# A graph network on one core: more target blocks whose edges are gathered instead of multiplied, and the gathered rows of two layers as bf16 planes

## The chip, the cores and the metric

The kernel runs on one core of one Trainium2 chip. The metric is the device time of one launch in microseconds; lower is better. Of the kernel before there are three timed runs and one profiled execution.

## The reference

6250 nodes with 128 features and 106250 directed edges (50000 in both directions and a loop at each node), edge features of 64, and edge weights. Four parts follow each other, each added to x and layer-normalised.

```python
x = _layernorm(x + _L0_gnn_ref(x, edge_index, edge_attr_64, ...))   # message MLP per edge, sum by target, GRU cell
x = _layernorm(x + _L1_gnn_ref(x, edge_index, W, bias, 6250))        # edges of both directions
x = _layernorm(x + _L2_gnn_ref(x, edge_index, W, b, prelu_w))        # edges as given, PReLU
x = _layernorm(x + _L3_gnn_ref(x, edge_index, edge_weight, ...))     # three weighted graph convolutions
...
# a graph convolution, up to order and bias:
msg = m[src] * norm[:, None]
out = jax.ops.segment_sum(msg, dst, num_segments=n_nodes)
```

The edges come sorted by target (`dst`). In what follows l1 is the second part, l2 the third, and l3a (128 to 256 features), l3b (256 to 256, and then to 128) and l3c the three convolutions of the fourth.

## The kernel before

**Sums over edges as matrix products.** The nodes are padded to 49 blocks of 128 (`NB`). A segment sum over all edges is a product of the features with a dense matrix of edge counts (`counts_fwd`, `counts_rev`, bf16) or of edge weights (`weights_fwd`, fp32), 6272 x 6272, which a *building stage* writes to HBM first. That stage goes through the 49 target blocks (`u`). For each it makes one-hots on VectorE (`one_hots`), multiplies them on TensorE (`blocks`), and ScalarE moves the results out of PSUM. For blocks below `NARROW = LOWS[0]` it makes the reverse counts alone (`light` blocks below); for the others also the forward counts and the weights, for which it multiplies the one-hots of the target by three bf16 parts of the weights (L590) and uses them in L771. Beside this run 208 *events* of the first part of the network (`message_sum`, L598 and L602, `add_sums`): four gathers by GpSimd of 128 rows each from `p_table` (L859), the products of the edge features, and the message sum. A fixed map (`at_place`) spreads them evenly over places: 7 for a light block, 13 for a full one. A stage of left-over edges and the GRU stage (seven chunks of seven blocks) follow.

**A layer.** `layer` is called five times, for l1, l2, l3a, l3b, l3c. Targets are taken in groups of `GB` = 4 blocks (13 groups, the last, group 12, of one block); the sources in 7 chunks of 7 blocks. `chunk` waits for the matrix of one group and chunk (`mat`, a DMA of SP, `slots` buffers) and multiplies it: for each source block one matmul of 512 columns, three for the bf16 planes of l1 and l2 (the fp32 features are split into three bf16 planes, exact with integer counts), one fp32 matmul (two passes in the trace) in l3a and l3c, two of them in l3b, whose features are 256 wide (`K` = 2). In l1 VectorE adds the forward and the reverse matrix first (`add_rev`, L1603).

**Low blocks.** The forward matrix isn't used, nor built, for the lowest target blocks: `LOWS` = 12 of them, in l3b (`lows` = 1) 20. As the edges are sorted by target, theirs are the first of the list. They are summed in *steps* of 4 x 128 edges: GpSimd gathers 4 x 128 rows of the layer's table from HBM into a ring of `RL` = 4 steps (3 in l3b) (L1344), VectorE makes one-hots of the target in a window of 64 (`low_hots`, L1572, times the weight in the l3 layers), TensorE multiplies rows and one-hots (`half_step`, L1380), VectorE adds the 64 columns to `acc` at an address read from a table (`add_sums`, L1585). There are `PER_GROUP * (n // GB - 1) + LATE_BY` steps: 52 for 12 blocks, 86 for 20. `beside` spreads them over the chunks after group 12's. In l1 the low groups still have a product, with the reverse matrix alone, after the others; in the other layers they have none.

**Tasks.** For each group a task ends the work: `own_part` adds the loop edges in PSUM, `take` (VectorE) adds the sums and, for a low group, `acc`; `conv` multiplies by the layer's weights, `finish` (VectorE) does bias and activation; in l3b `turn` transposes (L1446), ScalarE copies, `widths` multiplies again and `finish_wide` ends it; in the others `finish_norm` normalises; ScalarE stores the rows to the next layer's table. `at_task` tells at which chunk a task's pieces stand: a group's task begins at the second chunk (`FIRST` = 1) of the next group's product, a low group's at the fourth (`SECOND` = 3) of one of the last products. Every engine works through its list in that order. TensorE's list for a chunk is the product, then the steps, then the pieces; VectorE's is `add_rev`, `take`, the steps, `finish`.

```python
                        for p in range(len(products) + 1):
                            for ch in range(CHKS):
                                if p < len(products):
                                    chunk(p, ch)
...
                                if p < dense:
                                    for j in beside[p * CHKS + ch]:
                                        half_step(j)
```

## Time and profile before

| What | us |
|---|---|
| median of 3 runs (lowest, highest) | 5009.47 (5003.21, 5020.10) |
| the profiled execution, its own time | 5027.82 |
| its span, first to last instruction | 5026.0 |
| building stage, 12 light blocks | 265 |
| building stage, 37 full blocks | 1331 |
| GRU stage | 200 |
| l1: ten groups with both directions / three with the reverse one | 486 / 121 |
| l2 | 388 |
| l3a | 510 |
| l3b | 1003 |
| l3c | 483 |

Busy time over the span: TensorE 85%, its weight loads 58%, VectorE 52%, GpSimd 48%, ScalarE 20%. A busy TensorE isn't one at its peak, as matmuls are pipelined and their ends modelled. PEclk in the rows below is the clock that TensorE was granted, as a share of 2.4 GHz (the lower level, 1.2 GHz, is 0.5). A share of DMA is the mean over the core's 16 DMA engines. The stretches of the table were set by the first instructions of each stage.

### The profile page before, as it was taken

Reading aid. Unit: us, or ns where it says so; the run is one execution under the profiler, and the core shown is the slowest. Engines: PE = TensorE matmul, PEld = TensorE weight load, DVE = VectorE, ACT = ScalarE, POOL = GpSimd, SP = SyncE. Lnnn points to the kernel's source line nnn. Section 1 sums busy time; section 2 is a strip of 40 time slices with the busy share of each in tenths; the row PEclk is TensorE's granted clock in tenths of the full one; section 3 lists DMA queues with packets and bytes.
Section 4 is the critical chain, followed back from the end, with each engine's and each line's share of the span. In section 5 each row is a group of like instructions: output and inputs, shape, how many; then the busy total and the mean of one; then the engine's idle time right before and its main releaser. Section 6 shows DMA issues by size and latency. Waiting matters only on the chain. (4 is left out here: it accounts for less than half of the span.)

```text
span 5026.0 us, 76610 instructions
## 1 busy us (share of the span) xinstructions
PE 4260.3 (85%) x29343; PEld 2921.4 (58%) x29343; DVE 2617.9 (52%) x4972; ACT 987.3 (20%) x1919; POOL 2429.0 (48%) x2021
## 2 busy tenths in 40 slices
PE   3788999988998533588889997999899999998999
PEld 2667888878887523344445554555555555555554
DVE  5988989999989858455532352223111111111223
ACT  0335556655656412000000000000000000000000
POOL 3667878777888000356405643542244333313552
PEclk6778989999989766789899998999999999999999
DMA  4446777777777420789856767887444444437887
GB/s 153 119 125 208 238 223 235 236 234 227 239 234 239 142 79 26 222 284 311 286 163 210 220 204 246 309 300 279 145 165 168 147 151 143 148 120 249 310 302 249
DMA packets 624562, 1041.41 MB, mean 207 GB/s; under 512 B 87668, under 2 KB 419296, under 8 KB 623816
## 3 DMA queue, kind: packets, MB, share of 16 engines
q1 hardware_dynamic: 509244, 842.78, 48.9%
q0 software_dynamic: 70000, 154.79, 10.9%
q10 hardware_dynamic: 44956, 38.95, 2.5%
q8 instruction: 235, 3.85, 0.3%
q14 instruction: 127, 1.04, 0.1%
HBM read 743.43 MB, written 292.80 MB: 206 GB/s over the span
## 5 line engine op out<-in xcount | busy, mean ns | idle before, releaser
L859 POOL DMA_INDIRECT x<-p_table,src_i x832 | 1214.7, 1460 | 423.4 <-issue 221.3
L1406 PE MATMUL po_l3b<-mat_l3b,rows_b 128*128 128x512 f32 (+1 forms) x1568 | 639.3, 566 | 19.2 <-DMA mat_l3b<-weights_fwd 18.3
L1344 POOL DMA_INDIRECT rows_b<-x_table,low_src x416 | 455.7, 1095 | 324.3 <-PE pa_l L1380 193.7
L1344 POOL DMA_INDIRECT rows_a<-h_table,low_src x344 | 334.9, 974 | 549.7 <-PE pl_l3b L1380 451.9
L841 ACT CAST st_cnt<-ps_mat 128x512 bf16<-128x512 f32 x925 | 495.3, 591 | 509.8 <-PE ps_deg L756 463.4
L1406 PEld LDWEIGHTS po_l3b<-mat_l3b,rows_b 128*128 128x128 f32 x1568 | 289.4, 197 | 336.5 <-issue 316.4
L1406 PE MATMUL po_l3a<-mat_l3a,rows_a 128*128 128x512 f32 (+1 forms) x980 | 408.4, 571 | 23.7 <-DMA mat_l3a<-weights_fwd 22.9
L771 PE MATMUL ps_mat<-rows_a,hot_s 128*128 128x128 bf16 x5439 | 416.2, 230 | 9.9
L1406 PE MATMUL po_l3c<-mat_l3c,rows_a 128*128 128x512 f32 (+1 forms) x980 | 407.5, 571 | 14.5 <-DMA mat_l3c<-weights_fwd 13.7
L590 DVE TENSOR_TENSOR rows_a<-rows_a,slots 128x1792 bf16<-128x1792 bf16 (+1 forms) x222 | 410.7, 1885 | 1.6
L1585 DVE TENSOR_TENSOR acc_l3b<-acc_l3b,pl_l3b 128x128 f32 x86 | 24.8, 289 | 705.3 <-PE pl_l3b L1380 705.3
L1406 PE MATMUL po_l<-mat_l,rows_a 128*128 128x512 bf16 (+1 forms) x1470 | 330.3, 386 | 59.3 <-DVE mat_l L1603 58.4
L751 PE MATMUL ps_mat<-rows_a,hot_s 128*128 128x128 bf16 x1813 | 290.2, 226 | 102.1 <-DVE rows_a L590 76.1
L771 PEld LDWEIGHTS ps_mat<-rows_a,hot_s 128*128 128x128 bf16 x5439 | 337.4, 103 | 52.1 <-ACT st_wt L846 39.2
L754 PE MATMUL ps_mat<-hot_s,rows_a 128*128 128x256 bf16 x1225 | 327.6, 282 | 0.0
L1406 PE MATMUL po_l<-mat_l,rows_b 128*128 128x512 bf16 (+1 forms) x1470 | 309.3, 370 | 19.0 <-DMA mat_l<-counts_fwd 18.2
L752 PE MATMUL ps_deg<-slots,hot_s 128*128 128x1 bf16 x2401 | 292.4, 169 | 36.2 <-issue 20.4
L1344 POOL DMA_INDIRECT rows_a<-x_table,low_src x208 | 210.0, 1010 | 217.6 <-PE pa_l3a L1380 163.2
L1521 ACT COPY yt_l3b<-pc_l3b 128x512 f32<-128x512 f32 (+1 forms) x26 | 13.3, 564 | 1495.0 <-PE pc_l3b L1446 893.6
L1344 POOL DMA_INDIRECT rows_a<-m_table,low_src x208 | 206.4, 992 | 200.5 <-PE pa_l3c L1380 146.9
L1406 PEld LDWEIGHTS po_l3a<-mat_l3a,rows_a 128*128 128x128 f32 x980 | 180.6, 197 | 210.8 <-issue 186.4
L1406 PEld LDWEIGHTS po_l3c<-mat_l3c,rows_a 128*128 128x128 f32 x980 | 179.3, 197 | 200.1 <-issue 185.7
(393 smaller groups left out, 7011.7 us busy)
## 6 DMA issues: line engine op xcount, KB each, us to landing
weights_fwd<-st_wt SPq DMA_DIRECT2D x444, 256.0 KB
mat_l<-counts_fwd SPq DMA_DIRECT2D x126, 896.0 KB
mat_l3a<-weights_fwd SPq DMA_DIRECT2D x63, 1792.0 KB
mat_l3c<-weights_fwd SPq DMA_DIRECT2D x63, 1792.0 KB
mat_l3b<-weights_fwd SPq DMA_DIRECT2D x49, 1792.0 KB
counts_rev<-st_cnt SPq DMA_DIRECT2D x588, 128.0 KB
rev_l<-counts_rev SPq DMA_DIRECT2D x84, 896.0 KB
counts_fwd<-st_cnt SPq DMA_DIRECT2D x444, 128.0 KB
```

What stands on the lines that cost most here:

```text
L590: V.tensor_tensor(hot_w[:, h, v, 0:n, :], hot_d[:, h, 0:n, :], per_row(slots[:, u % 2, 2 + v, ks], P), ALU.mult).then_inc(hots_ready, 1)
L751: nc.tensor.matmul(ps_mat[:, b, q * P:(q + 1) * P], half, rows, start=True, stop=True)
L752: nc.tensor.matmul(ps_deg[:, 2 * k + q:2 * k + q + 1], half, slots[:, u % 2, NV, k:k + 1], start=False, stop=False)
L754: nc.tensor.matmul(ps_mat[:, b, rev_at:rev_at + len(halves) * P], rows, hot_s[:, h, j0 + j, 0:len(halves) * P], start=True, stop=True)
L771: mm = nc.tensor.matmul(ps_mat[:, f % 3, (2 * j + q) * P:(2 * j + q + 1) * P], half, hot_w[:, h, v, j0 + j, :], start=(v == 0), stop=(v == 2))
L841: nc.scalar.copy(st_cnt[:, q, :, j * 2 * P:j * 2 * P + n_col], ps_mat[:, f % 3, :].rearrange("p (d c) -> p d c", d=2)[:, :, 0:n_col]).then ...
L859: pool.indirect_dma_start(ring[:, j % RING, t * FD:(t + 1) * FD], None, p_table, bass.IndirectOffsetOnAxis(src_i[:, j * TH + t:j * TH + t ...
L1344: pool.indirect_dma_start(ring[:, j % RL, t, :], None, table, bass.IndirectOffsetOnAxis(low_src[:, j * TH + t:j * TH + t + 1].bitcast(U32), 0)
L1406: mm = nc.tensor.matmul(po[:, p % 2, k, 0:nb * P].rearrange("p (d c) -> p d c", c=P), rows[:, s, k * P:(k + 1) * P], cols, start=(s == 0 a ...
L1521: cp = nc.scalar.copy(y_t[:, k, 0:nb * P], pc[:, 0, k * GB * P:(k * GB + nb) * P])
L1585: V.tensor_tensor(to, to, pa[:, j % pas, 0:K * W].rearrange("p (k c) -> p k c", c=W), ALU.add).then_inc(added, 1)
```

## The change

`LOWS` goes from (12, 20) to (16, 24): blocks 12 to 15 are light in the building stage, all layers but l3b take 16 low blocks (69 steps), l3b 24 (103 steps). The forward product has one group less in each layer (l1: nine with both directions and four with the reverse one). With it come:

- `x_table0` and `x_table1`, which l1 and l2 gather from, hold rows of three bf16 planes (768 bytes) instead of 128 fp32 (512 bytes); the planes lie side by side for each block in SBUF (`planes_of`, `triples_of`), and the GRU stage and l1 store them from there, so after the last plane is made. Their steps multiply three bf16 planes by a bf16 one-hot (12 matmuls where fp32 had 8 passes). The l3 layers keep fp32 rows and weighted one-hots; `hot` gets room of its own.
- In l3b `acc` is a ring of 16 blocks (`LAP`), and `take` clears what it has read.
- Low tasks begin at the fourth or sixth chunk (`LATER`) of the first product by which their steps are done, instead of one in each of the last products; one list of starts (`starts`) now drives every engine. `finish` stands a chunk earlier in l3a.
- `half_step` stands between a chunk's source blocks instead of behind the chunk: one step after four blocks, two after three and five, three after two, four and six.
- `sums` and `y2` have one buffer instead of two in some layers; ScalarE's stores stand at the fifth chunk of a task.

```diff
-LOWS = (12, 20)
+LOWS = (16, 24)
+
+LAP = 4 * GB * P
...
-        tables = [nc.dram_tensor(f"x_table{i}", [NP, FD], F32).ap() for i in range(3)]
+
+        tables = [nc.dram_tensor(f"x_table{i}", [NP, 3 * FD], BF16).ap() for i in range(2)]
+        tables += [nc.dram_tensor("x_table2", [NP, FD], F32).ap()]
...
+            return rows[:, 0:3 * NP // 2].bitcast(BF16).rearrange("p (b q f) -> p q b f", q=3, b=NB)
+
+        def triples_of(rows):
+
+            return rows[:, 0:3 * NP // 2].bitcast(BF16).rearrange("p (b c) -> p b c", b=NB)
...
+                            chain.step(V.tensor_scalar(low_first[q][:], first_i[:, 0:low_steps[q]], LAP - 1, None,
+                                                       ALU.bitwise_and))
...
-                            sp.dma_start(tables[0].rearrange("(b p) f -> p b f", p=P)[:, js, :], y2[:, ch % 2]
+                            sp.dma_start(tables[0].rearrange("(b p) c -> p b c", p=P)[:, js, :], triples[:, js, :]
...
-                        V.tensor_tensor(y, xc, per_row(dis1[:, js], FD), ALU.mult).then_inc(rows_ready, 1)
-                        dve.wait_ge(rows_ready, ch + 1)
+                        chain.step(V.tensor_tensor(y, xc, per_row(dis1[:, js], FD), ALU.mult))
...
+                        V.tensor_copy(planes[:, 2, js, :], rest).then_inc(rows_ready, 1)
+                        dve.wait_ge(rows_ready, ch + 1)
...
+            RDT, row_n = (F32, wide) if exact else (BF16, 3 * P)
...
-            along = {}
-            if not both:
-                for q in low_groups:
...
-            FIRST, SECOND = 1, 3
...
+            FIRST, LATER = 1, (3, 5)
...
-            usable = sum(weights) - (0 if both else (CHKS - SECOND + 1) * weights[-1])
+            usable = sum(weights) - (0 if both else (CHKS - LATER[0] + 1) * weights[-1])
...
+            span = LAP if lows == 1 else low_n * P
+            begun = [((p + 1) * CHKS + FIRST, g) for p, g in enumerate(products)]
+            if not both:
+                free = [p * CHKS + at for p in range(1, len(products) + 1) for at in LATER]
+                for q in low_groups:
+                    at = next(n for n in free if sum(len(js) for js in beside[:n]) >= min(low_js, PER_GROUP * q + LATE_BY))
+                    free = [n for n in free if n > at]
+                    begun.append((at, q))
+            begun.sort()
+            tasks, starts = [g for _, g in begun], [n for n, _ in begun]
...
+            ENDS = starts[-1] + 5
...
+            FINISH = 1 if kind in ("hidden", "hidden2") else 2
...
+                once = 1 if exact else 2
+                sums = sb(f"sums_{name}", [P, once, K, GB * P], F32, c)
...
+                ys = 1 if kind in ("hidden", "hidden2") else 2
+                y2 = sb(f"y_{name}", [P, ys, GB, Fo], F32, c)
...
+                acc = sb(f"acc_{name}", [P, K, span + W], F32, c)
+                room = spare[:, 0:RL * TH * wide] if exact else spare[:, 0:RL * TH * row_n // 2].bitcast(BF16)
+                ring = room.rearrange("p (q t f) -> p q t f", q=RL, t=TH)
+                hot = sb(f"hot_{name}", [P, HL, TH, W], RDT, c)
...
+                def at_task(n):
+
+                    return [(f, n - at) for f, at in enumerate(starts) if 0 <= n - at < 5]
...
-                                    mm = nc.tensor.matmul(pa[:, j % pas, k * W:(k + 1) * W],
-                                                          ring[:, j % RL, t, k * P:(k + 1) * P], hot[:, j % HL, t, :],
-                                                          start=(t == 0), stop=(t == TH - 1))
+                                    for v in [k] if exact else range(3):
+                                        rows = ring[:, j % RL, t, v * P:(v + 1) * P]
+                                        mm = nc.tensor.matmul(pa[:, j % pas, k * W:(k + 1) * W], rows, hot[:, j % HL, t, :],
+                                                              start=(t == 0 and (exact or v == 0)),
+                                                              stop=(t == TH - 1 and (exact or v == 2)))
...
+
+                            steps = steps_at(n)
+                            after = [((i + 1) * CHK) // (len(steps) + 1) for i in range(len(steps))]
...
+                                if j == CHK - 1:
+                                    mm.then_inc(chunk_used, 1)
+                                for i, at in zip(steps, after):
+                                    if at == j:
+                                        half_step(i)
...
-                            for ch in range(CHKS):
-                                if p < len(products):
-                                    chunk(p, ch)
-                                if p == 0 and ch == EARLY - 1:
-                                    rest()
-                                if p < dense:
-                                    for j in beside[p * CHKS + ch]:
-                                        half_step(j)
-                                for f, piece in at_task(p, ch):
...
+                        for n in range(ENDS):
+                            p, ch = divmod(n, CHKS)
+                            if n == EARLY - 1:
+                                rest()
                             if p < len(products):
-                                own_part(with_products[p + 1][0], p % 2, False)
+                                chunk(n)
+                            for f, piece in at_task(n):
...
+                            for f, at in enumerate(starts):
+                                if at == n + 1 and at % CHKS in LATER:
+                                    own_part(f, (p - 1) % 2, True)
+                            if p < len(products) and ch == CHKS - 1:
+                                own_part(starts.index(n + 1 + FIRST), p % 2, False)
...
+                                act.dma_start(table_out.rearrange("(b p) c -> p b c", p=P)[:, js, :], stored[:, js, :]
...
+                                if piece == 4:
+                                    store(f)
...
-                                mark = V.tensor_tensor(s, s, acc[:, :, g * GB * P:(g * GB + nb) * P], ALU.add)
+                                at = g * GB * P % span
+                                mark = V.tensor_tensor(s, s, acc[:, :, at:at + nb * P], ALU.add)
                             mark.then_inc(taken, 1)
+                            if is_low(g) and lows == 1 and (g + 1) * GB < low_n:
+
+                                dve.wait_ge(taken, f + 1)
+                                dve.wait_ge(added, sum(len(js) for js in beside[:starts[f]]))
+                                end = at + nb * P
+                                if end == span:
+                                    chain.step(V.tensor_tensor(acc[:, :, 0:W], acc[:, :, 0:W], acc[:, :, span:], ALU.add))
+                                    end += W
+                                chain.step(V.memset(acc[:, :, at:end], 0.0))
...
-                            y = y2[:, f % 2, 0:nb]
...
+                            y = y2[:, f % ys, 0:nb]
+                            if f and kind == "hidden":
+                                dve.wait_ge(rows_ready, f)
...
-                            V.tensor_tensor(y, xc, per_row(dis_out[:, js], FD), ALU.mult).then_inc(rows_ready, 1)
-                            dve.wait_ge(rows_ready, f + 1)
+                            chain.step(V.tensor_tensor(y, xc, per_row(dis_out[:, js], FD), ALU.mult))
...
-                            chain.step(V.tensor_copy(made[:, 2, js, :], t))
+                            V.tensor_copy(made[:, 2, js, :], t).then_inc(rows_ready, 1)
+                            dve.wait_ge(rows_ready, f + 1)
...
+                        own_rows(0)
+                        for n in range(ENDS):
+
+                            if n + 2 < dense * CHKS and both:
+                                add_rev(n + 2)
+                            if n == EARLY - 1:
+                                rest()
+                            for f, piece in at_task(n):
+                                if piece == 0:
+                                    p = n // CHKS
+                                    take(f, (p - 1) % 2)
+                                    if f + 1 < TASKS:
+                                        own_rows(f + 1)
+                            for j in steps_at(n):
+                                if j + HL - 1 < low_js:
+                                    low_hots(j + HL - 1)
+                                add_sums(j)
+                            for f, piece in at_task(n):
+                                if piece == FINISH:
+                                    finish(f)
+                                if two and piece == 2:
+                                    finish_wide(f)
+                                if piece == 3 and kind in ("relu", "prelu", "last"):
+                                    finish_norm(f)
```

## Rows read from the trace of the kernel before

**Rows 1.** Stretches: start:end, us, busy us (instructions), TensorE clock, DMA share, GB/s.

```profile
122.00:387.00 265.00, 206.80 (x2146) 171.57 (x2144) 237.77 (x609) 96.79 (x186) 169.77 (x121) 0.77 0.40 119
387.00:1718.00 1331.00, 1203.73 (x15185) 1082.08 (x15185) 1199.85 (x2318) 798.05 (x1584) 1006.05 (x680) 0.91 0.72 231
...
2072.80:2521.30 448.50, 379.19 (x1877) 206.64 (x1878) 241.62 (x342) 7.20 (x18) 234.63 (x194) 0.91 0.90 295
...
2642.00:3030.00 388.00, 368.72 (x2088) 215.38 (x2088) 144.34 (x319) 10.53 (x26) 206.72 (x209) 0.97 0.66 206
3030.00:3540.00 510.00, 478.93 (x1598) 261.76 (x1598) 124.28 (x242) 0.00 (x0) 210.94 (x209) 0.97 0.79 280
3540.00:4543.00 1003.00, 921.79 (x3638) 569.23 (x3638) 170.23 (x345) 13.33 (x26) 335.88 (x345) 0.94 0.44 148
4543.00:5026.00 483.00, 459.96 (x1549) 246.65 (x1549) 135.82 (x319) 10.53 (x26) 207.35 (x209) 0.97 0.82 288
```

The busy times stand in the order TensorE, its weight loads, VectorE, ScalarE, GpSimd.

**Rows 2.** Groups by line, building stage: busy us, mean ns | idle before, releaser.

```profile
L771 PE MATMUL ps_mat<-rows_a,hot_s 128*128 128x128 bf16 x5439 | 416.2, 230 | 9.9
L590 DVE TENSOR_TENSOR rows_a<-rows_a,slots 128x1792 bf16<-128x1792 bf16 (+1 forms) x222 | 410.7, 1885 | 1.6
L751 PE MATMUL ps_mat<-rows_a,hot_s 128*128 128x128 bf16 x1813 | 290.2, 226 | 102.1 <-DVE rows_a L590 76.1 <-ACT st_cnt L841 23.4 <-DVE hot_s L580 1.7
...
L602 DVE TENSOR_TENSOR x<-pm,x 128x512 f32<-128x512 f32 x208 | 141.6, 681 | 1.2 <-PE pm L781 1.2
...
L598 DVE TENSOR_TENSOR hot<-iota_row,local 128x256 f32<-128x256 f32 x208 | 86.6, 416 | 0.7
```

**Rows 3.** Waits of GpSimd, 387 to 1718 us: us in total, times, longest.

```profile
POOL x L859 <- issue: 178.0, 578, 0.6
POOL x L859 <- DVE x L602: 75.9, 102, 7.6
```

**Rows 4.** Stretches of one group's product, L1406 alone: l1 twice, l2, l3a.

```profile
2171.20:2221.40 50.20, 34.33 (x147) 14.76 (x147) 0.90 0.90 298
2521.30:2557.20 35.90, 32.40 (x147) 14.21 (x148) 1.00 0.55 169
2705.10:2743.70 38.60, 32.70 (x147) 14.41 (x147) 1.00 0.71 221
3165.00:3215.00 50.00, 43.26 (x98) 18.20 (x99) 1.00 0.85 305
```

**Rows 5.** Gathers and their waits, 2072.8 to 2521.3, l2's, l3b's; ns min/median/max.

```profile
L1344 POOL DMA_INDIRECT rows_b<-x_table,low_src x194: 939/947/2757, 2071.1 to 2503.6; - x194
...
POOL rows_b L1344 <- PE pa_l L1380: 142.0, 24, 14.6
...
L1344 POOL DMA_INDIRECT rows_b<-x_table,low_src x208: 941/947/1346, 2652.3 to 2974.3; - x104
...
POOL rows_b L1344 <- PE pa_l L1380: 51.7, 20, 6.2
...
L1344 POOL DMA_INDIRECT rows_a<-h_table,low_src x344: 942/949/1807, 3552.4 to 4431.9; - x172
```

**Rows 6.** TensorE in order of time in l2, and all its step matmuls.

```profile
2693.50 4.70 PE L1406 MATMUL po_l<-mat_l,rows_b 128*128 128x512 bf16 x21
2698.03 1.00 PE L1380 MATMUL pa_l<-rows_b 128*128 128x64 f32 x8
2698.87 4.70 PE L1406 MATMUL po_l<-mat_l,rows_b 128*128 128x512 bf16 x21
...
L1380 PE MATMUL pa_l<-rows_b x416: 219/275/275, 2676.3 to 2991.7; 128*128 128x64 f32 x139
```

**Rows 7.** Waits of TensorE in l3b, 3540 to 4543 us.

```profile
PE pc_l3b L1446 <- DVE y_l3b L1636: 38.2, 11, 3.7
PE pl_l3b L1380 <- DVE acc_l3b L1585: 27.0, 42, 0.6
```

**Rows 8.** TensorE in order of time in l3b: start us, us, what, idle before.

```profile
3880.04 1.89 PE L1380 MATMUL pl_l3b<-hot_l3b,rows_a 128*128 128x64 f32 x16
...
3888.83 1.97 PE L1446 MATMUL pc_l3b<-ident,y_l3b 128*128 128x128 f32 x8 [3.67 <-DVE y_l3b L1636]
```

**Rows 9.** DMA issues of the GRU stage: times, KB each, median us to landing.

```profile
x_table<-y_gru SPq DMA_DIRECT2D x7, 448.0 KB, 3.0
```

170 lines of the change are left out of this document (65 added, 105 removed).

## The prediction

> **What bounds the kernel now.** The page comes first: TensorE is busy 85% of the span, but that is an average over stages with different limits. So I had the busy time of each engine in one stretch for each stage, and looked in each for what has no room left [rows 1]. The building stage has two paces: 12 light blocks take 265 us (22.1 each), 37 full ones 1331 us (36.0 each); in the full ones TensorE and VectorE are both about 90% busy. In l1 the DMA engines are 90% busy while its first groups run; in l2, l3a and l3c TensorE is busy nearly all the time; in l3b it is 92% busy at a mean granted clock of 0.94. Then I read single groups of target blocks [rows 4], the gathers [rows 5], the pace of a chunk [rows 6] and the waits of the wide layer [rows 7, 8].
>
> The profiled execution took 5027.8 us (span 5026.0); the median of the three timed runs is 5009.5, 18 lower. The sum is made against 5027.8, and that difference is carried over unchanged.
>
> **Building stage.** Blocks 12 to 15 become light. A full block has 6 weighted one-hot products that a light one lacks (222 = 37 x 6, 1.885 us each [rows 2]): 4 x 11.3 = 45 us less on VectorE. TensorE loses more, (416.2 + 290.2)/37 = 19 us a block, 76 in all [rows 2], so VectorE is the one to count. A second working, by pace: 4 x (36.0 - 22.1) = 56 us; but the message events are spread evenly over places, 7 in a light and 13 in a full block. The places fall from 565 to 541 (214 slots lie over them), so each full block gets 5.14 events where it had 4.92. An event costs VectorE 0.68 + 0.42 us [rows 2] and two small adds, by estimate 1.3 in all: 33 x 0.22 x 1.3 and the light blocks' share make 11 us given back, and 45 is left. The two agree: **-45**. GpSimd has 20% idle there; it takes (1006.05 + 178.0)/680 = 1.74 us a gather [rows 1, 3], 6.96 an event. Its 75.9 us of waiting [rows 3] must cover 33 x 0.22 x 6.96 = 50 more: it fits, barely. Bounds -35 (the gathers push back) and -56 (nothing given back).
>
> **GRU and the end of l1.** The store follows the last bf16 plane where it ran beside the plane arithmetic; it lands 3.0 us after its issue [rows 9]. Only the last store of each stage shows, +3 each; the others lie under the next chunk's work. Bounds 0 and +5.
>
> **Layer l1.** It had 10 both-ways groups and 3 with the reverse product alone; it gets 9 and 4. A both-ways group takes 50.2 us at a DMA share of 0.90 and 298 GB/s, so 15.0 MB; a reverse-only one 35.9 us [rows 4]. Of the 15.0 MB, 12.85 are matrices (2 x 49 x 128 x 512 x 2 bytes), 1.5 gathers (6 steps of 512 rows of 512 bytes), the rest the small loads and the store. Afterwards 69 steps stand in 8 full groups, 8.6 in each, with 768-byte rows: 3.4 MB, 16.9 in all with the larger store. As DMA is what is full, I price by bytes: 8 x 16.9/0.298 = 454 us where 448.5 stood [rows 1], +5. The fourth reverse-only group adds 35.9, the last store 3: **+44**. The lower bound is a group that stays at its pace with TensorE's 3.1 more steps: 8 x (50.2 + 2.6) = 422, so +13. GpSimd, outside its 142.0 us of waiting, took (448.5 - 142.0)/194 = 1.58 us a gather [rows 1, 5]; 276 gathers need 436 us, under 454; a tenth dearer they need 480, the upper bound of +70.
> The Trainium skill (SBUF — State Buffer, SBUF: two separate sides) says that a VectorE operation in a two-port mode locks GpSimd out of the port through which it writes descriptors. By that rule the 0.3 us that l1's gathers take above the others' 1.25 belong to the big bf16 adds, of which 7 in 70 go, and the 276 gathers would need about 402 us instead of 436; GpSimd is under the DMA's 454 by either.
>
> **Layer l2** is where I expect the bound to move. A group less is 32.4 us [rows 4]. A step costs TensorE 2698.87 - 2698.03 = 0.84 us [rows 6], so 17 more give back 14. Each step's 8 fp32 passes become 12 bf16 ones with weights of their own; the nearest row is the 128-column bf16 matmul, 416.2 us/5439 = 77 ns [rows 2], so 0.92 us for 12 (64 columns can only be less): no difference. That would be -18 if TensorE kept the pace. But GpSimd: 208 gathers from 2652.3 to 2974.3, less 51.7 us of waiting for TensorE [rows 5], are 1.305 us each, of which the instruction is 0.947. 276 of them need 360 us without any wait, to 3012.5, and the last step is done some 3 us later, at 3015.5. Now the last one ends at 2992 [rows 6], and the layer at 3030 [rows 1], 38 us on, in both orders the same five chunks without steps and the last task. So 3015.5 + 38 + 1 = 3054.5: **+24**. Bounds -18, and +38 with gathers at 1.35. A row's width does not matter to a gather's instruction, 0.947 us at 512 bytes and 0.949 at 1024 [rows 5]. Behind TensorE's new waits for gathered rows stand the chunk's remaining products and `own_part`; VectorE waits along for each step's sums, with 144 us of work in 388 [rows 1].
> The Trainium skill (DMA: Bandwidth & Descriptors, anatomy of one DMA on the GpSimd path) calls descriptor generation small: many can be sent before the cost shows. By that the gathers would not set l2's pace, and the first rival below would hold; this trace's 0.947 us a gather speaks against it.
>
> **Layers l3a and l3c.** A group less is 43.3 us [rows 4], 17 steps give back 14: -29. The gathers ask for 276 x 1.31 = 362 us (1.01 busy [rows 1] and 0.30 between), where 8 groups of some 53 less five chunks leave 394: covered. In l3a `finish` moves to a task's second chunk, so the low task's `conv` no longer meets a `pc` that is not yet read: -6 by estimate. **-35 and -29**, bounds -20 and -38 each.
>
> **Layer l3b** goes from 20 to 24 low blocks. A group of two halves less is 2 x 43.3 = 87. 17 more steps of 16 passes, 1.89 us each with overlap [rows 8], taken as 1.8: +31. The steps no longer stand in pairs at a chunk's end, where the second waits for VectorE's add: 27.0 us in 42 waits [rows 7] go. The transposes wait 38.2 us for VectorE's `finish` [rows 7], 3.67 at a time [rows 8]; it begins when the last step is added. With 3 steps in a chunk the last has one block of seven behind it (1.77 us): half goes, -19. Each such wait has lowered the clock for a while (0.94 here, 0.97 in l3a [rows 1]); I count nothing for that. Clearing the ring of `acc` is a microsecond of VectorE a low task, beside TensorE's chunk; VectorE is 17% busy here. **-102**. Bounds -56 (no wait goes) and -130 (the clock comes back too).
>
> **Sum.** -45 + 3 + 44 + 24 - 35 - 102 - 29 = -140: 5027.8 becomes 4888, and the median of 5009.5 becomes **4870**.
>
> **Rivals.** *The gathers don't set l2's pace*: -18 for +24, 4828. For it: gathers that need not wait might close their gaps of 0.3 us. Against: the gaps stand where nothing is waited for. 0.10.
> *l1 is not full of DMA but held by one bubble in each group*, and a group stays at 50.2 us: 402 where I have 454, 4818. For it: two directions and two buffers make it wait. Against: 0.90 holds over a whole group [rows 4]. 0.10.
> *Steps in mid-chunk stall the products* when their rows are late: 1 us in half of the layers' 310 later steps: 4870 + 155 x 0.5 = 4947. Against: rings of 4 steps, 3 in l3b. 0.08.
> *A row of three planes costs GpSimd more than a row of one*: this one ends on the other side. l2 pays 276 us for each us, l1 the same after 18 us of slack; it decides from 0.29 us a gather, where l2 has 1.305. Were each plane a piece of its own and the gather twice as long, l2 would pay 360 and l1 418: 5650. Against: rows of double width cost nothing more [rows 5]. For it: no gather in this trace has rows of 768 bytes. 0.06.
> The forecast itself: 0.66.
>
> **How the numbers follow.** The half bounds together (root of the squares of 10, 28, 28, 9, 9, 37) are some 57 us. The second rival lies within that below, the third just above: 4810 to 4940. Less than 0.3% (15 us) can't be told from no change here. All cases but the last lie 60 us or more below 5009, the last, at small prices, also near it: faster 0.92, within 0.3% 0.03, slower 0.05.
>
> **What the changed profile would show.** The building stage ends about 45 us earlier. In l1 the 9 groups last as long as the 10 did, at a DMA share of 0.9, then four stretches of 36 us. In l2 the gathers follow each other with hardly a wait for TensorE, and TensorE waits for gathered rows. l3a and l3c have 8 full groups of some 53 us. In l3b the steps' waits for VectorE are gone and those of the transposes halved. I am wrong if gathers get longer than 1.5 us, if l1's groups stay at 50 us, or if TensorE waits in mid-chunk in the fp32 layers.

## The result: 4800.4 us, 211 us less than before

The changed kernel takes 4800.4 us (median of 8 runs, 4793.66 to 4811.48) where the kernel before takes 5011.77 (8 runs, 5002.56 to 5032.39): ratio 0.9575, 95% interval 0.9556 to 0.9594. The forecast was 4870, in a range of 4810 to 4940; the time lies just under the range. The profiled execution of the changed kernel has a span of 4794.5 us and takes 4796.3, close to its median; that of the kernel before is 16 us above its own.

The stretches of the changed kernel answer to [rows 1] (start:end, us, busy us of TensorE, its weight loads, VectorE, ScalarE and GpSimd, then TensorE's granted clock, DMA share, GB/s): 12 blocks of the building stage, four that have become light, the 33 full ones, l1's both-ways groups, l1's reverse-only groups, l2, l3a, l3b, l3c.

```profile
122.00:387.00 265.00, 210.71 (x2189) 179.13 (x2186) 234.42 (x610) 97.78 (x188) 173.24 (x127) 0.77 0.42 121
387.00:473.00 86.00, 72.07 (x704) 59.63 (x705) 77.21 (x202) 31.08 (x59) 56.36 (x42) 0.72 0.43 122
473.00:1650.00 1177.00, 1060.72 (x13670) 953.72 (x13668) 1082.86 (x2093) 714.17 (x1423) 934.92 (x632) 0.94 0.75 236
...
2008.00:2438.70 430.70, 325.72 (x2127) 164.26 (x2128) 224.98 (x347) 6.36 (x16) 307.39 (x260) 0.88 0.93 307
2438.70:2600.70 162.00, 137.43 (x662) 65.45 (x660) 59.34 (x107) 4.17 (x10) 0.00 (x0) 0.95 0.56 172
2600.70:3013.40 412.70, 335.62 (x2355) 179.92 (x2355) 155.76 (x357) 10.53 (x26) 273.67 (x277) 0.92 0.67 212
3013.40:3490.90 477.50, 451.72 (x1637) 258.10 (x1637) 142.54 (x290) 0.00 (x0) 276.41 (x277) 0.97 0.81 281
3490.90:4337.80 846.90, 819.04 (x3714) 525.75 (x3714) 194.12 (x407) 13.31 (x26) 400.99 (x413) 0.99 0.51 171
4337.80:4794.00 456.20, 434.20 (x1587) 243.71 (x1587) 151.28 (x368) 10.53 (x26) 273.33 (x277) 0.97 0.82 285
```

With one rule for the boundaries in every trace (from a stage's first matmul to the next one's), this is where the time went; the last columns are the kernels run below (their medians come from three sessions on three chips, in which the kernel before took 5021.85 us for `e1` to `e4`, 5022.99 for `e5` to `e8` and 5014.42 for `e9` to `e12`):

```
us        before  after  diff  forecast | e1    e2    e3    e4    e5    e6    e7    e8    e9    e10
building   1708   1639   -69    -45     | 1702  1696  1650  1696  1640  1642  1635  1647  1650  1650
GRU         230    230     0     +3     |  230   229   230   231   231   231   230   231   226   228
l1          606    629   +23    +44     |  614   605   627   633   629   609   603   631   614   609
l2          391    413   +22    +24     |  387   390   415   366   341   411   410   412   412   412
l3a         506    478   -28    -35     |  499   504   475   503   476   477   480   477   476   475
l3b        1005    847  -158   -102     |  897   955  1030   897   850   852  1002   811   847   808
l3c         479    457   -22    -29     |  479   478   456   485   458   456   453   457   459   457
median     5012   4800  -211   -140     | 4910  4972  4973  4913  4724  4780  4935  4773  4776  4742
```

The building stage varies from kernel to kernel: 1696 to 1710 in the five traces with 12 light blocks, 1635 to 1650 in the eight with 16. Their means, 1702 and 1644, are 58 us apart; the profile of the kernel before was a high one. With -58 the stages add up to -221, against -211 in the medians.

In l3b the transposes are nearly the only work for which TensorE still waits for VectorE (view: waits of TensorE; us in total, times, longest), which answers to [rows 7]:

```profile
PE pc_l3b L1480 <- DVE y_l3b L1685: 11.8, 10, 3.3
```

### The profile page after: what moved, and what is told of

It is laid out like the page before. It is cut to its first block and busy times, and to the rows that moved or that the text cites. A ratio compares the mean times of both kernels' runs of the same rounds, so it can differ in the third digit from the quotient of the medians.

```text
span 4794.5 us, 77608 instructions
## 1 busy us (share of the span) xinstructions
PE 3982.7 (83%) x29391; PEld 2746.1 (57%) x29391; DVE 2637.8 (55%) x5171; ACT 935.4 (20%) x1819; POOL 2754.3 (57%) x2361
## 5 line engine op out<-in xcount | busy, mean ns | idle before, releaser
L1368 POOL DMA_INDIRECT rows_b<-x_table,low_src x552 | 595.3, 1078 | 210.7 <-issue 165.0
L1368 POOL DMA_INDIRECT rows_a<-h_table,low_src x412 | 400.0, 971 | 331.2 <-PE pl_l3b L1407 196.2
L1436 PE MATMUL po_l3b<-mat_l3b,rows_b 128*128 128x512 f32 (+1 forms) x1372 | 560.8, 555 | 18.6 <-DMA mat_l3b<-weights_fwd 17.5
L853 ACT CAST st_cnt<-ps_mat 128x512 bf16<-128x512 f32 (+1 forms) x825 | 440.8, 590 | 443.4 <-PE ps_deg L768 397.8
L1436 PEld LDWEIGHTS po_l3b<-mat_l3b,rows_b 128*128 128x128 f32 x1372 | 239.3, 194 | 236.5 <-issue 216.9
L783 PE MATMUL ps_mat<-rows_a,hot_s 128*128 128x128 bf16 x4851 | 362.6, 227 | 8.5
L1368 POOL DMA_INDIRECT rows_a<-x_table,low_src x276 | 275.5, 998 | 132.0 <-issue 83.5
L1368 POOL DMA_INDIRECT rows_a<-m_table,low_src x276 | 272.4, 987 | 121.0 <-issue 86.4
L763 PE MATMUL ps_mat<-rows_a,hot_s 128*128 128x128 bf16 x1617 | 255.9, 224 | 85.3 <-DVE rows_a L598 65.8
L783 PEld LDWEIGHTS ps_mat<-rows_a,hot_s 128*128 128x128 bf16 x4851 | 292.8, 102 | 45.6 <-ACT st_wt L858 35.7
L793 PE MATMUL pm<-w1eT,rows_a 65*128 65x128 f32 x1664 | 254.2, 300 | 25.0 <-DVE x L610 24.9
```

What stands on the lines that cost most here:

```text
L763: nc.tensor.matmul(ps_mat[:, b, q * P:(q + 1) * P], half, rows, start=True, stop=True)
L783: mm = nc.tensor.matmul(ps_mat[:, f % 3, (2 * j + q) * P:(2 * j + q + 1) * P], half, hot_w[:, h, v, j0 + j, :], start=(v == 0), stop=(v == 2))
L793: mm = nc.tensor.matmul(pm[:, j % 2, t * FD:(t + 1) * FD], edge[:, i % 2, (h * TH + t) * P:(h * TH + t + 1) * P], w1eT[:], start=True, sto ...
L853: nc.scalar.copy(st_cnt[:, q, :, j * 2 * P:j * 2 * P + n_col], ps_mat[:, f % 3, :].rearrange("p (d c) -> p d c", d=2)[:, :, 0:n_col]).then ...
L1368: pool.indirect_dma_start(ring[:, j % RL, t, :], None, table, bass.IndirectOffsetOnAxis(low_src[:, j * TH + t:j * TH + t + 1].bitcast(U32), 0)
L1436: mm = nc.tensor.matmul(po[:, p % 2, k, 0:nb * P].rearrange("p (d c) -> p d c", c=P), rows[:, s, k * P:(k + 1) * P], cols, start=(s == 0 a ...
```

## The experiments

Each was run beside the kernel before on the same chip; a ratio is to that kernel.

### The order of the wide layer, alone

`e1`, the kernel before with its steps inside the chunk:

```diff
...
                             for j in range(CHK):
...
+                                for i, at in zip(steps, after):
+                                    if at == j:
+                                        half_step(i)
...
-                                if p < dense:
-                                    for j in beside[p * CHKS + ch]:
-                                        half_step(j)
```

> The kernel before with one thing of the change: half_step stands between the source blocks of a chunk, sizes and all else as before. Theory (clock): in l3b the 27 us of the steps' waits go, and with 2 steps a chunk the last has two of seven blocks behind it, so the transposes' 38 us of waits fall under 5; with them goes most of the 133 us that l3b spends at the lower clock, worth some 45 us: l3b from 1005 to about 895, the whole 5012 to about 4900. Rival (waits alone, the clock is worth nothing): l3b about 942, the whole about 4948. Second rival (l3b's surplus comes from the new sizes and the places of the tasks): l3b 980 or more. In both theories the other layers move by less than 10 us.

Measured: 4910.37 us, ratio 0.9783 (0.9764 to 0.9802). Its l3b, as a stretch and in its waits:

```profile
3533.30:4429.80 896.50, 874.22 (x3638) 533.76 (x3638) 171.61 (x351) 13.32 (x26) 335.57 (x345) 0.99 0.50 166
```

```profile
PE pc_l3b L1452 <- DVE y_l3b L1639: 5.0, 10, 3.3
```

l3b loses 108 us without a change of size. 60 are waits: the 27.0 of the steps, and 33 of the transposes' 38.2 [rows 7]. The other 48 stand in the busy time: 3638 matmuls take 921.79 us before [rows 1] and 874.22 here, at a granted clock of 0.94 and 0.99. The same kernel's l1 is 8 us longer than before, an unasked-for result that returns below.

`e2`, the kernel before with l3b's `turn` and what follows it one chunk later, so that only the transposes' waits go:

```diff
-                                    if two and piece == 1:
-                                        turn(f)
                                     if two and piece == 2:
+                                        turn(f)
+                                    if two and piece == 3:
                                         widths(f)
...
-                                    if two and piece == 2:
+                                    if two and piece == 3:
                                         finish_wide(f)
```

> The kernel before with the transposes of l3b (and what follows them) one chunk later, so that TensorE doesn't wait for finish; the steps stay in pairs behind the chunk. Theory (clock): 38 us of waits go and the lower clock with them, about 40 more: l3b from 1005 to about 925. Rival (waits alone): about 967. If the clock fell for the steps' short waits of 0.6 us, it stays low and l3b is about 967 as well, but with PEclk still 0.94.

Measured: 4971.61 us, ratio 0.991 (0.9893 to 0.9926).

```profile
3526.70:4481.60 954.90, 900.95 (x3638) 552.03 (x3638) 170.44 (x351) 13.32 (x26) 335.31 (x345) 0.96 0.46 156
```

```profile
PE pl_l3b L1380 <- DVE acc_l3b L1585: 27.1, 42, 0.6
...
PE pc_l3b L1437 <- ACT yt_l3b L1521: 6.3, 5, 1.3
PE pc_l3b L1446 <- DVE y_l3b L1636: 3.3, 1, 3.3
```

-50 for the layer, 955 us, between the 925 of the theory and the 967 of its rival: 35 of waits (38.2 to 3.3), less 6 for new ones behind ScalarE's copy, and 21 of busy time. So less than half of the clock's 48 goes with the eleven waits of up to 3.7 us; the rest stays with the pairs of steps and the forty-two waits of 0.6 us inside them, which are still here.

`e3`, the changed kernel with its steps behind the chunk again:

```diff
-                                for i, at in zip(steps, after):
-                                    if at == j:
-                                        half_step(i)
+                            for i in steps:
+                                half_step(i)
```

> The changed kernel with its steps behind the chunk again. Theory (clock): in l3b some 60 steps wait 0.6 us each for VectorE's add, the transposes wait 3.7 us each again, and the clock falls as in the kernel before: l3b from 847 to about 960, the whole 4800 to about 4915. Rival (waits alone): l3b about 920, the whole about 4875. l2, paced by its gathers, moves by less than 10 us by either.

Measured: 4972.79 us, ratio 0.9903 (0.9886 to 0.992); l3b is 1030 us, 70 above even the theory's 960.

```profile
3498.90:4529.30 1030.40, 932.35 (x3715) 619.83 (x3715) 194.78 (x408) 13.32 (x26) 400.51 (x413) 0.87 0.43 141
```

```profile
PE pl_l3b L1407 <- DVE acc_l3b L1623: 42.9, 66, 1.0
PE pc_l3b L1479 <- DVE y_l3b L1684: 38.0, 11, 3.7
```

TensorE in order of time shows how, here (start, us, what, idle before)

```profile
3910.68 1.90 PE L1407 MATMUL pl_l3b<-hot_l3b,rows_a 128*128 128x64 f32 x16
3913.22 1.97 PE L1407 MATMUL pl_l3b<-hot_l3b,rows_a 128*128 128x64 f32 x16 [0.65 <-DVE acc_l3b L1623]
3915.83 2.76 PE L1407 MATMUL pl_l3b<-hot_l3b,rows_a 128*128 128x64 f32 x16 [0.65 <-DVE acc_l3b L1623]
3922.27 1.97 PE L1479 MATMUL pc_l3b<-ident,y_l3b 128*128 128x128 f32 x8 [3.67 <-DVE y_l3b L1684]
3924.03 3.40 PE L1454 MATMUL po_l3b<-diag_l3b,rows_b 128*128 128x128 f32 x16
```

with the granted clock in two stretches around it (the third number from the end; the columns are those of [rows 1]),

```profile
3910.70:3916.80 6.10, 4.81 (x42) 4.59 (x40) 2.09 (x6) 0.00 (x0) 2.83 (x3) 1.00 0.80 281
3916.80:3927.00 10.20, 6.53 (x31) 6.34 (x31) 3.34 (x4) 1.07 (x2) 7.76 (x9) 0.50 0.44 135
```

and the changed kernel at the same place of a task:

```profile
3835.95 1.90 PE L1407 MATMUL pl_l3b<-hot_l3b,rows_a 128*128 128x64 f32 x16
3837.68 1.94 PE L1436 MATMUL po_l3b<-mat_l3b,rows_b 128*128 128x512 f32 x4
3841.51 1.09 PE L1480 MATMUL pc_l3b<-ident,y_l3b 128*128 128x128 f32 x8 [1.90 <-DVE y_l3b L1685]
3842.44 1.95 PE L1455 MATMUL po_l3b<-diag_l3b,rows_b 128*128 128x128 f32 x16
```

Eight transposes take 1.97 us against 1.09, sixteen own-row matmuls 3.40 against 1.95: with three steps in a row and two waits between them the clock falls, the last step already takes 2.76 for 1.90, and the wait of 3.67 finds it down and leaves it down. The layer stands 183 us above that of the changed kernel: 69 are waits (80.9 against 11.8), 113 busy time for one matmul more (932.35 against 819.04). The lower clock costs more than the waits beside which it falls.

Which of the waits brings it down? In l3b of the kernel before the clock stands at its lower level in 21 stretches, 133 us in all. Eighteen of them begin while the second step of a pair runs or at most 2.2 us after its end; the other three stand in the layer's first chunks and its last task. In ten of the eighteen the transposes' wait follows the pair and the low stretch is mostly longer (up to 10.2 us). `e2`, without those waits, still has eleven low stretches at pairs; `e1`, without pairs, has none between the layer's first chunks and its last task. In `e8` below nine transposes' waits of 1.9 us stand without a pair, and the clock falls right after two of them. So it falls mainly where steps follow each other, and the transposes' wait prolongs it. Whether the 0.6 us between two steps does it or the two blocks of 64-column matmuls side by side, no run separates: every pair has both.

`e4`, the changed kernel with the sizes before, `LOWS = (12, 20)` for `(16, 24)`:

> The changed kernel with LOWS = (12, 20), so everything but the sizes. Theory: of the 211 us some 100 came from the order within the layers (nearly all in l3b) and 110 from the sizes. Building stage +45 to +68, l1 -10 to -25, l2 -20 to -35 (TensorE sets the pace again), l3a and l3c +25 each, l3b +50: the whole about 4910. Rival (the sizes brought nearly all but the 46 us of waits that I had counted): about 4965.

Measured: 4912.94 us, ratio 0.9781 (0.9765 to 0.9797). l3b is 897 us, as in `e1`; the sizes are worth 897 - 847 = 50 there. l1 did not fall by the 10 to 25 us that were expected; at 633 it is 4 above the changed kernel's. l2 falls from 391 to 366. The order alone gave 4 of these 25 us (387 in `e1`); that the rest is the bf16 steps' is read from the trace, as no run has them alone. TensorE in l2 of the changed kernel shows a step between products,

```profile
2710.77 0.51 PE L1407 MATMUL pa_l<-hot_l,rows_b 128*128 128x64 bf16 x12
2711.12 1.46 PE L1436 MATMUL po_l<-mat_l,rows_b 128*128 128x512 bf16 x6
```

and all its step matmuls in l2 (ns min/median/max, first and last start):

```profile
L1407 PE MATMUL pa_l<-hot_l,rows_b x828: 189/193/242, 2627.0 to 2967.8; 128*128 128x64 bf16 x166
```

0.35 us from start to start for twelve matmuls, where the fp32 step of eight took 0.84 [rows 6]. 52 steps by 0.49 are 25 us, enough for the 21 that the order leaves.

### The gathers of l2

`e5`, the changed kernel with half of l2's gathers, its matmuls kept; half of l2's gathered rows are left out of the sums:

```diff
+            GT = 2 if name == "l2" else TH
...
-                            for t in range(TH):
+                            for t in range(GT):
                                 pool.indirect_dma_start(
...
-                            pe.wait_ge(gathered[j % RL], 16 * TH * (j // RL + 1))
+                            pe.wait_ge(gathered[j % RL], 16 * GT * (j // RL + 1))
...
-                                        rows = ring[:, j % RL, t, v * P:(v + 1) * P]
+                                        rows = ring[:, j % RL, t % GT, v * P:(v + 1) * P]
```

> The changed kernel, but in l2 a step gathers two sets of 128 rows instead of four and multiplies each twice: half of l2's gathered rows are left out, TensorE's matmuls stay. Theory (GpSimd's gathers pace l2, at 1.3 us each): l2 falls to TensorE's pace. With the old sizes and the new order it took 366 us; a group less is 32 and 17 steps of 0.43 us (measured there, a chunk with a step 4.9 us and one without 4.5) give back 7, so about 341 instead of 413, and the whole about 4730. Rival (l2 is held by something else, the matrices' DMAs or the tasks): l2 moves by less than 15 us.

Measured: 4724.13 us, ratio 0.9401 (0.9368 to 0.9433); l2 takes 341 us for 413, as the theory of the gathers had it, and the rival (the matrices' DMAs or the tasks, under 15 us) is refuted; TensorE has its 2354 matmuls in both. The waits of the changed kernel in l2 say the same; TensorE waits for rows (put down to "issue"), GpSimd for almost nothing:

```profile
POOL rows_b L1368 <- issue: 82.9, 263, 2.9
...
PE pa_l L1407 <- issue: 49.1, 23, 3.8
...
POOL rows_b L1368 <- PE pa_l L1407: 4.0, 13, 0.3
```

and of `e5`:

```profile
POOL rows_b L1369 <- PE pa_l L1408: 109.2, 46, 11.1
```

### The width of the rows, and l1

`e6`, the changed kernel with 512 of each row's 768 bytes gathered in l1 and l2 (the third plane is zero, and the rows are others of the table, so the sums leave out their parts):

```diff
+            GW = wide if exact else 2 * P
+            narrow = table if exact else table.rearrange("n c -> (n c)").rearrange("(m d) -> m d", d=2 * P)
...
-                                    ring[:, j % RL, t, :], None, table,
+                                    ring[:, j % RL, t, 0:GW], None, narrow,
...
+                        if not exact:
+                            chain.step(V.memset(ring[:, :, :, 2 * P:], 0.0))
```

> The changed kernel, but l1 and l2 gather 512 of each row's 768 bytes (the third plane of the gathered rows is left out, and other rows are read than the right ones); the number of gathers and of matmuls stays. Theory (l1's both-ways groups are paced by the bytes of DMA, l2 by the number of gathers): l1 loses 69 x 512 x 256 bytes = 9.0 MB, at 307 GB/s 29 us: 629 becomes about 600, l2 stays within 5 us; the whole about 4770. Rival (l1 is paced by the number of gathers, or by a bubble in each group): l1 stays within 8 us.

Measured: 4780.26 us, ratio 0.951 (0.948 to 0.9539); l1 609 for 629, l2 411 for 413. The bytes do cost l1 something, 20 us and not the 29 of the theory; l2 doesn't feel them.

`e7`, the kernel before with the new size of the narrow layers alone, `LOWS = (16, 20)` for `(12, 20)`:

> The kernel before with LOWS = (16, 20) alone: fp32 rows, the steps behind the chunk, the old places of the tasks. Theory: building stage -56; l1 about +7 (8 groups of 15.6 MB at 298 GB/s are 419 us where 448 stood, a fourth reverse-only group 36); l2 paced by GpSimd, whatever its rows are, so about 413 as in the changed kernel; l3a and l3c -25 each; l3b as before, 1005. The whole about 4940. Rival (l2's gathers take longer for their 768 bytes, or by the places of the steps): with 512-byte rows l2 falls, to about 375.

Measured: 4935.0 us, ratio 0.9826 (0.9799 to 0.9853). l2 takes 410 us with 512-byte rows, so the rival's 375 is refuted; l1 is 603, 3 below the kernel before where +7 was expected.

`e9`, the changed kernel with fp32 rows in the first two layers:

```diff
-        tables = [nc.dram_tensor(f"x_table{i}", [NP, 3 * FD], BF16).ap() for i in range(2)]
-        tables += [nc.dram_tensor("x_table2", [NP, FD], F32).ap()]
+        tables = [nc.dram_tensor(f"x_table{i}", [NP, FD], F32).ap() for i in range(3)]
...
-            RDT, row_n = (F32, wide) if exact else (BF16, 3 * P)
+            RDT, row_n = F32, wide
...
```

> The changed kernel with its first two sum layers put back to fp32 rows: tables of 512-byte rows, fp32 one-hots, steps of 4 matmuls, the row stores of the GRU stage and of l1 from y as before; sizes, order of the layers and all else stay changed. Theory (the 768-byte rows cost l1 some 25 us by their bytes beside the matrix loads, and nothing in l2, where the count of gathers sets the pace): l1 from 629 to about 604 us, l2 between 405 and 418, the other stages as in the changed kernel; 4775 us in all (4765 to 4787). Rival A (the planes also shorten the steps on TensorE, which l1 needs: 0.43 against 0.84 us a step for 69 steps in l1 and in l2): l1 and l2 together give back up to 50 us of the 25, and the time stays at 4800 or goes above. Rival B (l1's loss comes from the order of the layer, not from the rows): l1 stays at 629 and the time at 4800.

Measured: 4776.26 us, ratio 0.9522 (0.9506 to 0.9538). l1 and l2 of `e7`, then of `e9`:

```profile
1966.90:2569.60 602.70, 505.69 (x2668) 283.56 (x2669) 291.63 (x467) 10.54 (x26) 326.27 (x278) 0.91 0.81 260
2569.60:2979.20 409.60, 362.41 (x2078) 218.66 (x2078) 155.83 (x357) 10.53 (x26) 270.14 (x277) 0.94 0.62 191
```

```profile
1977.50:2591.70 614.20, 504.17 (x2667) 282.65 (x2667) 291.70 (x467) 10.54 (x26) 319.55 (x278) 0.92 0.80 255
2591.70:3003.30 411.60, 361.70 (x2077) 218.45 (x2077) 155.52 (x357) 10.53 (x26) 271.87 (x277) 0.94 0.61 190
```

l2 takes 410 to 415 us in every kernel with 276 gathers, whatever the rows and the steps are, though the fp32 steps cost TensorE 26 us more of busy time (361.70 against 335.62): it is paced by GpSimd. l1 came to 614, not to the expected 604; that the whole met its 4775 is partly luck. These runs share l1's +23 out: the sizes -3 (`e7`), the wide rows +15 (`e9` against the changed kernel), and the new order +8 to +12 (`e1` against before, `e9` against `e7`). But beside the wide rows the steps' places are worth only 2 (`e3`, with its steps behind the chunk, 627 against 629). Why the order costs l1 about ten with fp32 rows is not settled: in `e1` the products wait 65.6 us for VectorE's sums of both directions where 58.4 stood before, and the layer's own sums 56.2 for 52.4.

### More low blocks in the wide layer

`e8`, the changed kernel with `LOWS = (16, 28)` (the one-hots and the row of the building stage's last part stand in a dead tile, for room):

> The changed kernel with LOWS = (16, 28): l3b has one group less again and 120 steps, four in most chunks (two small tiles of the stage of left-over edges lie in a dead one for room). Theory (TensorE still paces l3b): -86.6 for the group, + 17 x 1.77, so l3b 847 to about 791, the whole about 4745. Rival (the gathers overtake: 4 steps of 4 gathers of 1.27 us are 20.3 us, a chunk with four steps is 19.2 us and more where a task stands in it): l3b about 820 or more, with TensorE waiting for gathered rows.

Measured: 4773.23 us, ratio 0.9502 (0.9472 to 0.9533); l3b 811 us for 847.

```profile
PE pc_l3b L1481 <- DVE y_l3b L1686: 20.4, 10, 3.3
```

The gain was sized too high by 20 us: 9 are the transposes' waits, up from 11.8, 3.5 are waits of steps for gathered rows, and the busy time fell by 48 us (819.04 to 770.60) where 56 was expected. The rival had l3b at 820 or more; the gathers don't overtake yet, but they begin to show.

`e10`, `e8` and `e9` together:

> As the run with fp32 rows, and 28 low blocks in the wide layer in place of 24. Both savings lie in different layers (l1 some -25 us by the rows, l3b some -36 us by the smaller matrix), so theory: they add up, l1 about 604, l3b about 811, the rest as in the changed kernel; 4748 us (4735 to 4762), the shortest of all versions. Rival (the later stages share a limit, as the clock, so that one saving takes back the other): over 4765 us.

Measured: 4742.2 us, ratio 0.9462 (0.9436 to 0.9489), the shortest of the versions that leave nothing out. l1, then l3b:

```profile
1981.60:2590.50 608.90, 500.63 (x2667) 281.41 (x2668) 291.60 (x467) 10.54 (x26) 320.06 (x278) 0.92 0.80 257
3477.70:4285.60 807.90, 765.91 (x3790) 518.28 (x3790) 215.24 (x462) 13.32 (x26) 468.49 (x481) 0.99 0.53 175
```

The two savings add up, as far as medians of different sessions tell: 24 and 27 us alone, 58 together. l1 came to 609 and l3b to 808, for the expected 604 and 811.

### What sets the pace of a full building block

Two runs of the kernel before, each with one engine's weighted work of the blocks 13 to 16 cut.

```diff
+                            m_n, w_n = (1, 1) if 13 <= u < 17 else (n, P)
-                            V.tensor_tensor(hot_w[:, h, v, 0:n, :], hot_d[:, h, 0:n, :],
+                            V.tensor_tensor(hot_w[:, h, v, 0:m_n, 0:w_n], hot_d[:, h, 0:m_n, 0:w_n],
```

> The kernel before with VectorE's six weighted one-hot products (11.3 us a block, 6 x 1.885) of the four full blocks 13 to 16 left out (one element of each is made; the weight matrices of these blocks then come from left-over data). Theory A (VectorE sets the pace of the full blocks): these four blocks fall from 36 us towards the 22 to 25 us of light blocks or to where TensorE holds, -40 to -45 us. Theory B (TensorE's some 150 weight matmuls, 11.3 us a block at 77 ns, set it): 0 to -5 us, as these matmuls stay. Theory C (both are near the limit, so that one alone gives a part): -10 to -30 us.

Measured: 5002.73 us, ratio 0.997 (0.9955 to 0.9985): -12 in the medians.

```diff
+                                    parts = range(1) if 13 <= u < 17 else range(3)
-                                    for v in range(3):
+                                    for v in parts:
...
```

> The kernel before with the weight matmuls of TensorE for the full blocks 13 to 16 cut from three parts to one (98 matmuls of 77 ns fewer a block, 7.5 us), VectorE's products stay. Left out: two of the three weight parts of these blocks. Theory A (VectorE sets the pace): 0 to -5 us. Theory B (TensorE sets it): about -30 us. Theory C (both near the limit): in between, and with the run without the products it says which of the two gives the most.

Measured: 5014.75 us, ratio 0.9997 (0.9986 to 1.0009): nothing. The four blocks as a stretch, first in the kernel before, then without VectorE's products, then with one weight part:

```profile
387.40:534.70 147.30, 133.92 (x1665) 120.66 (x1663) 131.23 (x254) 86.16 (x170) 120.93 (x77) 0.90 0.70 223
```

```profile
388.00:514.90 126.90, 122.91 (x1664) 109.77 (x1662) 97.73 (x261) 85.70 (x170) 101.97 (x81) 0.99 0.82 259
```

```profile
389.00:538.20 149.20, 130.85 (x1370) 116.71 (x1369) 130.91 (x253) 85.74 (x172) 114.69 (x77) 0.78 0.69 220
```

Without the products the stretch is 20 us shorter in the trace (12 in the medians), where VectorE lost 33.5: it falls to 97.73 us, and then TensorE holds the stretch, busy 122.91 of 126.90. Without the matmuls nothing moves, as VectorE still has its 131. So VectorE comes first and TensorE 3 to 5 us a block behind it; the size change takes work off both, and a block gains the whole 14 us between the two paces.

In `e11` a gather takes 101.97/81 = 1.26 us where it took 120.93/77 = 1.57, though nothing of GpSimd's own was changed. The traces show when gathers are long. In l1 of the kernel before 69 of the 193 gathers that start in the both-ways groups run beside one of the big adds (L1603) and take 1.63 us (median), the other 124 take 0.947; one that starts inside an add takes 2.26 us and ends after it (start, us, what):

```profile
2173.63 0.95 POOL L1344 DMA_INDIRECT rows_b<-x_table,low_src  x1 [0.30 <-issue]
2174.30 2.02 DVE L1603 TENSOR_TENSOR mat_l<-mat_l,rev_l 128x3584 bf16<-128x3584 bf16 x1 [2.58 <-DMA rev_l<-counts_rev]
2174.89 2.26 POOL L1344 DMA_INDIRECT rows_b<-x_table,low_src  x1 [0.30 <-issue]
```

The Trainium skill (SBUF — State Buffer, SBUF: two separate sides) gives the port pair that VectorE and GpSimd share to one of them for a whole instruction, when VectorE runs in a two-port mode or reads two SBUF inputs against a GpSimd instruction that reads SBUF. The adds and the products of L590 read two SBUF tensors, and a gather reads its row numbers from one; the traces agree with that, by the 1.63 us against 0.947.

## Why the prediction was wrong

The direction, every layer's sign and the price of l2 held; the size did not, by 71 us. The step that failed is in l3b, as the prediction put it: "Each such wait has lowered the clock for a while (0.94 here, 0.97 in l3a [rows 1]); I count nothing for that." That nothing was 48 us of busy time, and the clock fell less by those waits than by the steps that stood in pairs, which the new order takes apart. None of the signs that the prediction named for being wrong came: the gathers kept their 0.949 us (median), l1's groups went to 53.8 us, and no step of the fp32 layers waits for rows.

- **Layer l3b, -158 for -102.** Clock: counted at 0, measured 48 (`e1`), the largest single miss; I had it only in a bound, at 28. Steps' waits: 27, as forecast. Transposes: 38.2 fell to 11.8, so 26 went and not 19. Sizes: 50 (`e4`), forecast 56; these 50 are net of the 7 by which the transposes' waits grow with the third step (5.0 in `e1`, 11.8 after). The bound of -130 was too small by 28.
- **Building, -58 for -45.** The 56 of the second working was right. The events given back do show in VectorE's work, busy 32.8 us in each full block where it was 32.4 [rows 1], but not in the time, for which I had 11 us: the 33 full blocks keep their pace (1177.0/33 = 35.7 us against 36.0). "VectorE is the one to count" was half true: it is the first limit, but taken from it alone nearly the same work was worth 12 to 20 (`e11`). That -45 came within 13 of the measured -58 is partly luck, as the 45 us of VectorE's work are not what the blocks gained by.
- **Layer l1, +23 for +44.** The both-ways stretch took 430.7 us where I had 454, at 307 GB/s: together 132 MB, so 16.5 a group for my 16.9. The transfer rate was mis-sized: I took the 298 of a group with a DMA share of 0.90 as the ceiling, and at 0.93 there was 3% more. The second rival (a bubble per group, 50.2 us) was nearly true for fp32 rows: in `e7` a group with 8.6 steps takes (2409.7 - 2000.3)/8 = 51.2. In the changed kernel it takes 53.8. GpSimd, outside its 41.8 us of waiting, took (430.7 - 41.8)/260 = 1.50 us a gather for 1.58, as fewer of them run beside an add; the prediction's guess that the big adds lengthen l1's gathers is borne out, though the two-port mode that it named is not shown for them.
- **Layer l2, +22 for +24.** Right, and for its reason: 276 gathers without a wait. The first rival is refuted by `e5`. The Trainium skill (DMA: Bandwidth & Descriptors, anatomy of one DMA on the GpSimd path) calls descriptor generation small. Here the gather's own instruction on GpSimd is 0.95 of the 1.3 us that set a whole layer's pace, and the measurement decides. A step's price on TensorE was wrong (0.92 for 0.35). That this didn't show is luck, as TensorE was not what l2 waited for; had it been, the same misreading would have cost 69 x 0.57 = 39 us.
- **l3a and l3c, -28 and -22 for -35 and -29.** The sizes alone gave -26 in each (`e7`: 480 and 453 us) where I had -29; all other edits together gave -2 in l3a, where I had -6 for `finish`, and +4 in l3c, where I had nothing.
- **GRU +0 for +3**, within its bounds.
- **Rows of three planes** cost GpSimd nothing: the gathers' median in l1 and l2 is 949 ns for 947, so the fourth rival is out.
- **Mid-chunk steps**, the third rival, priced at +77 in all (its own words, 1 us in half of 310 steps, make 155): in the wide layer no step waits for a row, and the order gives 108. In l2 steps do wait for rows, 49.1 us, but no less behind the chunk (51.2 us in `e3`, the layer 415 us for 413). In l1 the new order costs 8 to 12 us with fp32 rows and 2 with the wide ones (`e3`); the sign holds there alone.

The three large misses lie on one side, l3b -56, l1 -21, building -13; l3a and l3c give 14 back, l2 and GRU take 5 more. That is -81 in the stages, -71 in the medians.

## What to carry to other kernels

Price a wait of TensorE twice: once as idle time, and once by what the busy time of the same matmuls would be at a full clock (the granted clock of the stretch, 0.94 here, says whether there is something to win); here the second was 48 of 108 us, and 113 of 183 where steps stood three in a row. Look also at what ran before the clock fell: here it was mostly not the longest wait but short blocks of narrow matmuls in a row. Where two engines are near their limits in one stage, a cut on one is worth only the distance to the other, and a size change that cuts both is worth the difference between the paces. And a change that bundles several edits is worth taking apart afterwards: the fp32 rows, where they had been replaced, were the better choice by 15 us in l1 and no worse in l2, and with 28 low blocks the kernel comes to 4742 us.

## What the runs showed of the hardware

- A weight load with its 64-column matmul costs far less in bf16 than in fp32: twelve pairs 0.35 us from start to start, eight fp32 pairs 0.84, that is 29 against 105 ns a pair, and less than half of the 77 ns of a 128-column bf16 matmul [rows 2].
- Fewer matmuls hardly made TensorE less busy: with 295 fewer in a stretch of four blocks (`e12`) it is busy 130.85 us for 133.92, at a granted clock of 0.78 for 0.90. Here most of the time freed on an engine that is not the limit went into a lower clock.
- A gather of 128 rows costs GpSimd the same 0.95 us (median) at 512, 768 and 1024 bytes a row, and about 1.3 with what lies between two of them; beside an add of two large SBUF tensors on VectorE it takes 1.63 (l1 of the kernel before).
- In l3b of the kernel before the clock fell at 18 of the 42 pairs of steps, blocks of 16 fp32 matmuls of 64 columns with 0.6 us between the two; with every step between products (`e1`) it fell at none of them.
